# Edge counts of a four-layer GNN: one-column PSUM clears, and each window stored in two halves

### Which function is being tuned?

```python
def _segment_sum(src, seg, n):
    return jax.ops.segment_sum(src, seg, n)
# L0
aggr = jax.ops.segment_sum(x[src], dst, num_segments=x.shape[0])
h = aggr @ W_rel + b_rel + x @ W_root
# L1
agg = jax.ops.segment_sum(h[edge_src], edge_dst, num_segments=N) * inv_deg
return h @ W_self.T + agg @ W_neigh.T + b
```

### What was edited?

The clears of an epoch from the third on write one column (column 511 of each bank) instead of 500; the first two epochs clear all 512. What earlier epochs left in blocks that an epoch doesn't add to stays in PSUM, and is copied to the window with the rest. The shared block is therefore read back only where the epoch begins in the block in which the last one ended, and otherwise from a block of zeros behind the window (one block wider buffers). Three small VectorE operations and one small DMA find this out. Each store is two DMAs, of partitions 0 to 63 and 64 to 127, each with a semaphore of its own, and each waits for the same half of the window before.

```diff
@@ -268,7 +268,8 @@
         far = iota_si[:, :].bitcast(F32)
         b0 = tmp(early, "epoch_block", [1, EPOCHS])
         odd = tmp(early, "odd_epochs", [EPOCHS, 1])
-        joint = tmp(early, "epoch_steps", [EPOCHS, SLOTS], F16)
+        joint = tmp(early, "epoch_steps", [EPOCHS, SLOTS + 2], F16)
+        carried, begun_new = tmp(early, "carried_from", [EPOCHS, 1]), tmp(early, "block_is_new", [EPOCHS, 1])
         jr, turns = tmp(early, "step_slot", [EPOCHS, STEPS_OF]), tmp(early, "slot_bank", [EPOCHS, STEPS_OF])
         s_tabin, s_dlast, s_raw = Dma(sem("s_tabin")), Dma(sem("s_dst_last")), Dma(sem("s_raw_weights"))
         s_rowed, s_joint = Dma(sem("s_step_rows")), Dma(sem("s_epoch_firsts"))
@@ -314,6 +315,7 @@
         V.did(V.after().memset(ones16[:, :], 1.0))
         V.did(V.after().memset(centre[:, :], -(WD - 1) / 2.0))
         blocked = V.did(V.after().memset(bs[:, :], 1.0))
+        no_last = V.did(nc.vector.memset(joint[0:1, SLOTS:SLOTS + 2], 0.0))
 
         ios = A.did(A.after(sio).activation(iota_s[:, :], iota_si[:, :], ACT.Copy))
         A.did(A.after(io).activation(iota[:, :], iota_i[:, :], ACT.Copy))
@@ -370,6 +372,10 @@
         nc.sync.wait_ge(*s_rowed.now())
         s_joint.did(nc.sync.dma_start(joint[:, 0:STEPS_OF],
                                       step_row[0:1, 0:STEPS].rearrange("a (e k) -> (a e) k", k=STEPS_OF)))
+        nc.sync.wait_ge(*no_last)
+        s_joint.did(nc.sync.dma_start(joint[1:EPOCHS, SLOTS:SLOTS + 2],
+                                      step_row[0:1, 0:STEPS].rearrange("a (e k) -> (a e) k", k=STEPS_OF)
+                                      [0:EPOCHS - 1, STEPS_OF - 2:STEPS_OF]))
         s_joint.did(nc.sync.dma_start(joint[:, STEPS_OF:SLOTS],
                                       step_row[0:1, STEPS:STEPS + EPOCHS].rearrange("a (e k) -> (a e) k", k=1)))
         s_par.did(nc.sync.dma_start(wrel[:, :, :], a["L3_gnn_w1"].rearrange("r d e -> d r e")))
@@ -463,8 +469,12 @@
                 copied = A.did(nc.scalar.activation(twice, twice.bitcast(I32), ACT.Copy))
                 V.need(s_joint.now(), idn)
                 V.did(nc.vector.tensor_scalar(jr[:, :], joint[:, 0:STEPS_OF], joint[:, 0:1], None, ALU.subtract))
-                V.did(nc.vector.tensor_scalar(steprow[:, STEPS_OF:SLOTS], joint[:, 0:1], joint[:, STEPS_OF:SLOTS],
+                V.did(nc.vector.tensor_scalar(carried[:, :], joint[:, 0:1], joint[:, STEPS_OF:SLOTS],
                                               float(CELLS), ALU.subtract, ALU.mult))
+                V.did(nc.vector.tensor_scalar(begun_new[:, :], joint[:, 0:1], joint[:, SLOTS + 1:SLOTS + 2], None, ALU.subtract))
+                V.did(V.after().scalar_tensor_tensor(out=begun_new[:, :], in0=carried[:, :], scalar=-float(SPANNED * CELLS),
+                                                     in1=begun_new[:, :], op0=ALU.add, op1=ALU.mult))
+                V.did(V.after().tensor_tensor(steprow[:, STEPS_OF:SLOTS], carried[:, :], begun_new[:, :], ALU.subtract))
                 V.did(V.after().tensor_scalar(turns[:, :], jr[:, :], float(SLOTS // 4), None, ALU.is_ge))
                 for q in (2, 3):
                     V.did(V.after().scalar_tensor_tensor(out=turns[:, :], in0=jr[:, :], scalar=float(q * SLOTS // 4),
@@ -736,7 +746,7 @@
 
         early.close()
         build = ExitStack()
-        filled = [tmp(build, "adj_window", [P, SPANNED * CELLS]), arena[:, 0:SPANNED * CELLS]]
+        filled = [tmp(build, "adj_window", [P, (SPANNED + 1) * CELLS]), arena[:, 0:(SPANNED + 1) * CELLS]]
         G.need(V.now(), T.now(), A.now())
         wiped = [G.did(nc.gpsimd.memset(filled[j][:, SLOTS * CELLS * (1 - j):], 0.0)) for j in (0, 1)]
         G.need(copied)
@@ -752,7 +762,7 @@
         relled = G.did(G.after().tensor_tensor(relf, dstf[:, :, :],
                                                dstf[:, :, 0:1].to_broadcast([P, KT, P]), ALU.subtract))
         s_seg = Dma(sem("s_segments"))
-        s_adj = sem("s_adj_stored")
+        s_adj, s_adj_high = sem("s_adj_stored"), sem("s_adj_high_stored")
         root_n = sem("s_first_root")
         s_held = [Dma(sem("s_chunk0")), Dma(sem("s_chunk1"))]
         held = [None, arena[:, :].rearrange("p (b h w) -> p b h w", h=HI, w=WD)]
@@ -780,7 +790,7 @@
             places = []
             for v in loaded:
                 places += [v % 0x10000, v // 0x10000]
-            return [nc.s_assert_within(v, 0, (SPANNED - 1) * CELLS if k % SLOTS == STEPS_OF else 4096 - CELLS,
+            return [nc.s_assert_within(v, 0, SPANNED * CELLS if k % SLOTS == STEPS_OF else 4096 - CELLS,
                                        skip_runtime_bounds_check_because="made on the chip") for k, v in enumerate(places)]
 
         def places_of_epochs(first, stop):
@@ -796,8 +806,8 @@
                 if e > 1:
                     nc.tensor.wait_ge(eout_n, e - 1)
                 for j in range(4):
-                    nc.tensor.matmul(half[:, j * 512:j * 512 + SLOTS // 4 * CELLS], zeros[:, 0:P],
-                                     zeros[:, 0:SLOTS // 4 * CELLS], start=True, stop=False)
+                    lo, n = (j * 512 + 511, 1) if e > 1 else (j * 512, 512)
+                    nc.tensor.matmul(half[:, lo:lo + n], zeros[:, 0:P], zeros[:, 0:n], start=True, stop=False)
                 nc.tensor.wait_ge(ehot_n, e + 1)
                 places = place.pop(e)
                 for k in range(STEPS_OF):
@@ -808,13 +818,15 @@
                                          start=False, stop=False)
                 m.then_inc(estep_n, 1)
                 for j in range(1 if e else 0, 4):
-                    m = nc.tensor.matmul(half[:, j * 512:j * 512 + 1], zeros[:, 0:P], zeros[:, 0:1], start=False, stop=True)
+                    m = nc.tensor.matmul(half[:, j * 512 + 511:j * 512 + 512], zeros[:, 0:P], zeros[:, 0:1], start=False, stop=True)
                 if e == 0:
                     T.need(regged)
                     place.update(places_of_epochs(0, 2))
                     place.update(places_of_epochs(2, GROUP))
                 if e:
                     nc.tensor.wait_ge(eout_n, e)
+                    if e == 1:
+                        T.need(*wiped)
                     m = nc.tensor.matmul(half[:, 0:CELLS], ident[:, :],
                                      filled[(e - 1) // GROUP % 2][:, bass.ds(places[STEPS_OF], CELLS)],
                                      start=False, stop=True)
@@ -833,6 +845,7 @@
                     nc.scalar.wait_ge(*wiped[1])
                 elif w:
                     nc.scalar.wait_ge(s_adj, 16 * (w - 1))
+                    nc.scalar.wait_ge(s_adj_high, 16 * (w - 1))
                 for g in range(GROUP):
                     e = w * GROUP + g
                     if e == 1:
@@ -857,14 +870,17 @@
                 first = nc.sync.value_load(windowrow[0:1, w:w + 1], min_val=0, max_val=KT * P * CELLS)
                 if w == WINDOWS - 1:
                     nc.sync.wait_ge(s_adj, 16 * w)
+                    nc.sync.wait_ge(s_adj_high, 16 * w)
                     nc.sync.wait_ge(ebuilt_n, GROUP * w + 1)
-                    load_blocks(0, 1, 0, SPANNED)
+                    load_blocks(0, 1, 0, SPANNED + 1)
                 nc.sync.wait_ge(eout_n, GROUP * (w + 1))
-                if w:
-                    nc.sync.wait_ge(s_adj, 16 * w)
-                nc.sync.dma_start(adj[:, bass.ds(first, SPANNED * CELLS)], filled[w % 2][:, :]).then_inc(s_adj, 16)
+                for stored, lo in ((s_adj, 0), (s_adj_high, P // 2)):
+                    if w:
+                        nc.sync.wait_ge(stored, 16 * w)
+                    nc.sync.dma_start(adj[lo:lo + P // 2, bass.ds(first, SPANNED * CELLS)],
+                                      filled[w % 2][lo:lo + P // 2, 0:SPANNED * CELLS]).then_inc(stored, 16)
                 if w == EARLY_AT:
-                    load_blocks(0, 1, SPANNED, CHUNK)
+                    load_blocks(0, 1, SPANNED + 1, CHUNK)
                 if w == 3:
                     nc.sync.wait_ge(*relled)
                 if 3 <= w < 3 + KT:
@@ -898,6 +914,7 @@
         held[0] = tmp(dense, "adj_chunk", [P, CHUNK, HI, WD])
         dsum = B1T[:, NP - DST:NP].rearrange("p (b w) -> p b w", w=WD)
         nc.sync.wait_ge(s_adj, 16 * WINDOWS)
+        nc.sync.wait_ge(s_adj_high, 16 * WINDOWS)
         nc.sync.wait_ge(eout_n, EPOCHS)
         nc.sync.wait_ge(ehot_n, EPOCHS)
         nc.sync.wait_ge(ebuilt_n, EPOCHS)
```

### What does the profiler show before the change?

The page is one execution under the profiler, slowest core; times in us unless marked ns, Lnnn a source line. Parts: engine busy times, 40 slices in busy tenths (PEclk is TensorE's granted clock), DMA queues, the critical chain, the costliest instruction groups (busy, mean ns, idle before and its releaser), DMA issues.

```text
span 4052.8 us, 41747 instructions
## 1 busy us (share of the span) xinstructions
PE 2984.1 (74%) x12193; PEld 1963.2 (48%) x12193; DVE 1898.4 (47%) x4179; ACT 721.4 (18%) x1959; POOL 2354.8 (58%) x2464
## 2 busy tenths in 40 slices
PE   6888999978888888885766666666686666666666
PEld 4666455556566666654433443434343344343334
DVE  7776875588888888886411111111131111111111
ACT  4552010024344344443200000000020000000000
POOL 3000000067777777772377777777747777777776
PEclk8888999989999899997755555555585555555555
DMA  5778564554444444540422222112242222221212
GB/s 185 304 301 333 226 247 185 213 133 112 113 118 116 113 112 117 117 112 14 156 52 53 53 53 53 53 52 53 52 164 52 53 53 53 52 53 53 53 52 64
DMA packets 237828, 456.10 MB, mean 113 GB/s; under 512 B 64678, under 2 KB 184420, under 8 KB 232236
## 3 DMA queue, kind: packets, MB, share of 16 engines
q1 hardware_dynamic: 159820, 291.46, 20.1%
q0 software_dynamic: 77792, 161.98, 16.2%
HBM read 336.69 MB, written 116.52 MB: 112 GB/s over the span
## 4 chain that ended last, share of the span: by engine, by line
POOL 55%; PE 20%; issue 18%; DVE 3%; ACT 2%; DMA 2%; SPq 0%; ACTq 0%; DVEq 0%; POOLq 0%
POOL edge_buffers L657 37%; POOL round_buffers L1276 17%; PE sums L925 10%; PE sums L807 3%; PE sums L799 2%; PE sums L1790 2%; PE sums L818 1%; ACT chunk_and_window L843 1%; ACT adj_window L843 0%; PE sums L1398 0%; DMA chunk_and_window<-adj 0%; POOL scale_t L1649 0%; DVE logits L1475 0%; PE sums L1102 0%; DMA adj<-chunk_and_window 0%
## 5 line engine op out<-in xcount | busy, mean ns | idle before, releaser
L657 POOL DMA_INDIRECT edge_buffers<-rel_table,relidx x1612 | 1531.5, 950 | 569.4 <-issue 490.7
L685 PE MATMUL sums<-edge_buffers 128*128 128x128 f32 x3224 | 1253.8, 495 | 746.8 <-DMA edge_buffers<-rel_table,relidx 742.8
L685 PEld LDWEIGHTS sums<-edge_buffers 128*128 128x128 f32 x3224 | 801.8, 310 | 1201.9 <-issue 1200.5
L668 DVE TENSOR_SCALAR edge_buffers<-iota,rel 128x128 f32<-128x128 f32 x1612 | 334.0, 298 | 1641.3 <-PE sums L685 1641.3
L1276 POOL DMA_INDIRECT round_buffers<-xs_t,srcs x806 | 763.5, 947 | 549.1 <-DMA xs_t<-round_buffers 303.7
L716 ACT ACTIVATE trio<-sums,c_L_b 128x256 f32<-128x256 f32 (+1 forms) x16 | 8.0, 502 | 2015.8 <-PE sums L691 2015.8
L1320 PE MATMUL sums<-round_buffers,ident 128*128 128x408 f32 x620 | 279.9, 535 | 33.1 <-DMA round_buffers<-xs_t,srcs 29.3
L1323 PEld LDWEIGHTS sums<-round_buffers 128*128 128x128 f32 x1612 | 243.2, 197 | 76.7 <-issue 66.4
L1420 ACT ACTIVATE trio<-sums 128x128 f32 x806 | 224.3, 278 | 278.6 <-PE sums L1398 208.5
L1081 POOL IOTA trio<- 128x806 int32 x1 | 0.8, 805 | 457.1 <-ACT H L598 457.1
L1398 PE MATMUL sums<-round_buffers 128*128 128x128 f32 x1612 | 243.4, 302 | 3.0 <-DVE round_buffers L1481 2.0
(11 more groups left out here) (335 smaller groups left out, 2881.4 us busy)
## 6 DMA issues: line engine op xcount, KB each, us to landing
round_buffers<-xd_t SPq DMA_DIRECT2D x806, 68.0 KB
chunk_and_window<-adj SPq DMA_DIRECT2D x9, 5600.0 KB, 16.8
adj_chunk<-adj SPq DMA_DIRECT2D x8, 5600.0 KB, 16.1
adj<-adj_window SPq DMA_DIRECT2D x11, 3850.0 KB, 11.5
adj<-chunk_and_window SPq DMA_DIRECT2D x10, 3850.0 KB, 12.4
edge_buffers<-rel_table,relidx POOLq DMA_INDIRECT x1612, 2.5
rel_table<-table_stages SPq DMA_DIRECT2D x50, 512.0 KB, 2.7
round_buffers<-xs_t,srcs POOLq DMA_INDIRECT x806, 2.6
```

What stands on the lines that cost most here:

```text
L657: nc.gpsimd.indirect_dma_start(slot(t), None, table[:, :], bass.IndirectOffsetOnAxis(ap=index[:, t:t + 1], axis=0)).then_inc(slot_sem(t), 16)
L668: made = nc.vector.tensor_scalar(round_hots(i)[:, k, :], iota[:, :], rel[:, t:t + 1], None, ALU.is_equal)
L685: added = nc.tensor.matmul(sums[:, bass.ds(place[k], P)], slot(t), round_hots(i)[:, k, :], start=False, stop=False)
```

### How fast was the old version?

| quantity | before |
|---|---|
| time, median of 3 runs | 4053.75 us |
| profiled execution, its own time | 4054.06 us |
| its span in the trace | 4052.8 us |
| TensorE matmul busy | 2984.1 us (74%) |
| VectorE busy | 1898.4 us (47%) |
| ScalarE busy | 721.4 us (18%) |
| GpSimd busy | 2354.8 us (58%) |
| steps of the epochs, L807 | 1596 matmuls, 126.4 us busy |
| clears of the epochs, L799 | 336 matmuls, 103.6 us busy |
| copies to the windows, L843 | 84, 154.7 us busy |

### Faster or slower?

The kernel now needs 2.7% more time.

The changed kernel takes 4164.0 us (median of 9 runs; 10 runs of the kernel before beside it have 4053.09 us). The ratio is 1.027, with a 95% interval of 1.0260 to 1.0281: 111 us slower. One of the nine runs, of 10804 us, is far outside all others and is not in the ratio.

A forecast was written before the change was run, and what follows sets the result against it. In the edge count, the copy-and-carry loop was taken to set the pace inside a window, with clears counting where one begins. 4053.75 - 16 (windows) + 1 (start) = about 4039 us, range 4025 to 4050 us.

The forecast's parts named there:

- the one on the stores: Window stores in the edge count: off the path save the last but one; same bytes in halves, so nothing counted.
- stand for 2.4 us: Where a window begins: TensorE has stood for 2.4 us, its sequencer loading registers, before clears and steps follow in series.
- The gain of the clears: Window beginnings and second epochs in the edge count: twenty windows times 0.8 us make 16 us less.
- the 0.6 us forecast: First epoch of a window: clears and steps take 0.3 to 1.0 us less, 0.6 us in the mean.
- the 2.1 us forecast: Steps at the beginning of a window: 2.1 us, after 0.25 us of clears, in place of 2.7 to 3.4 us together.
- long clears hide the slow issue of the steps: Steps at a window's beginning: the sequencer seems to need some 0.11 us for each, which long clears hide.
- the clears are not in the loop of copy and shared block: Inside a window: copy and shared block set the pace, clears are outside that loop, so those epochs stay at 2.6 us.
- The 0.2 us for the second epoch: Second epoch of a window, often still at 1.2 GHz: some 0.2 us more gained.
- The strongest way to the other side: Edge count: less work keeps TensorE at 1.2 GHz, takes back the gain and adds 10 us: 4064 us; chance of slower 0.07.
- slower issue: Term of the strongest way to the other side: adds as much again as the slower shared block in some 60 epochs.
- The small operations and the DMA at the start: Start of the kernel: the extra DMA and three small operations cost about 1 us.
- what the edge count loses reaches the end: Edge count to end of kernel: all that is gained should reach the end, since the multiplication follows in series.

### Why was the prediction wrong?

The prediction was 4039 us, 15 us faster; the kernel took 4164.0 us in place of 4053.1 us, 2.7% slower.

**The main cause: each store out of one half of the partitions.** The failed step is the one on the stores: that they lie off the path and move the same bytes in halves, so that nothing is counted for them. Out of partitions 0 to 63, and then 64 to 127, the DMA engines moved 227 GB/s of busy time in place of 415, and a window's store took 21.9 us from its first issue to its last landing in place of 12.4 us. So stores were still in flight when TensorE's sequencer loaded its registers for the next window. The prediction had TensorE stand for 2.4 us there, and left that as it was. The 42 register loads took 151.6 us in place of 57.1 us, the longest 6.37 us in place of 1.38 us. That is 94.5 us of the 102 us that the edge count lost, and a window came to 19.2 us in place of 14.1 us. The stores themselves were the last thing waited for only at the end of the stage. At the beginning of a window, ScalarE could have used its buffer 1.5 us or more before TensorE had a block ready.

With one store put back and all else of the change kept, the kernel took 4052.7 us beside 4055.4 us of the kernel before, and the register loads 57.3 us. With the halved stores alone in the kernel before it took 4169.4 us, and the loads 147.5 us. With halves of even and odd partitions in place of low and high ones it took 4053.4 us, at 415 GB/s of busy time, and the loads 57.5 us. So it is neither the number of transfers, nor the second semaphore, nor the clears, but which partitions a half holds.

The Trainium skill, "SBUF — State Buffer", section "Door 1: The DMA port swizzle (why `[64,N]` ≈ `[32,N]`)", gives a reason for the two rates: bit 6 of the partition's number picks one of two sets of eight DMA ports, so partitions 0 to 63 reach eight of sixteen, and its asymptote for eight is about 218 GB/s, for sixteen 436. The rates agree roughly: the low and high halves moved 216 GB/s with the engines 95% busy (227 GB/s of busy time), and whole windows 415 GB/s of busy time. The section "Can I just issue two DMAs to hit both halves?" says of two concurrent ones, one at partition 0 and one at 64, that they serialize, and the 216 GB/s of two halves in flight together agree. It also calls one transfer over all 128 partitions the only way to all ports; here halves of even and odd partitions moved 415 GB/s of busy time, and the measurement decides. No run here shows the ports themselves; that even and odd partitions are fast is what the map would have, since either set holds partitions below and above 64.

**The gain of the clears: sized at 16 us, and nearly all given back.** With one store the first copy of a window came 5.34 us after the last of the window before, against 6.04 us: 0.70 us less, near the 0.6 us forecast. The steps behind the short clears took 2.27 us in most windows, a little more than the 2.1 us forecast, so the reading that long clears hide the slow issue of the steps held. What failed is the sentence that the clears are not in the loop of copy and shared block, so that those epochs stay at 2.6 us. They are not in it, but they kept the clock up. Without them the granted clock between 80 and 320 us was 0.55 in place of 0.86 (with one store and wide clears in every epoch it was 0.86 again), the shared block's matmuls took 0.75 us in place of 0.46, and the copies of the third and fourth epoch came 2.81 and 2.88 us after the one before, in place of 2.60 and 2.63. That is 0.46 us a window given back. The 0.2 us for the second epoch came out as 0.06. The net is 0.3 us a window; the multiplication began 3.9 us earlier (348.7 us against 352.6), and the time of the kernel can't be told from that before (ratio 0.9985 to 1.0004).

The Trainium skill, "TensorE: Matmul & The Clock Gate", section "What's actually happening", says that the clock is set by how busy the array has been recently. The rows agree in direction: with clears of one column in place of 500 around the same steps, the granted clock was 0.55 in place of 0.86.

**The strongest way to the other side** was this clock, with 4064 us: in some 60 epochs the shared block takes 0.27 us longer, and slower issue adds as much again. By these terms alone the price is 32 us on top of 4039 us, which makes 4071 us, so the sum was off as well. Its mechanism came true, and its price was too high. It took hold in two epochs of a window, slower issue added nothing that shows (2.88 us between copies in place of 2.59 is what the matmuls grew by), and it took back the gain and added nothing. The halved store, which did the damage, was not among the rivals.

**What held.** The small operations and the DMA at the start cost nothing that shows: with one store and wide clears the kernel took 4060.5 us beside 4059.2 us. And what the edge count loses reaches the end (102 us when the multiplication begins, 106 us of the span).

**What stays open.** Why the register loads slow down is not shown. They were long where stores of low and high halves were in flight. In the kernel before they stayed at 1.36 us where a load into all partitions kept the DMA engines busy at 428 GB/s. No run has them in the middle of a store of 128 partitions, or of even and odd ones, which had nearly landed by then. So whether the low rate of the halves slows the loads, or only the longer time in flight brings the two together, is open; a run with the register loads moved away from the store would tell.

Wide clears in only the third and fourth epoch brought the clock to 0.80, and some windows to 13.4 us, but in 8 of 18 the slow stretch reached into the third epoch and its wide clears, and the time stayed as before (1.0004, interval 0.9995 to 1.0013). That the clock takes the gain back is shown by the distances of the copies; whether some other order of clears would keep the gain was not tried.

### What carries over to other kernels?

Before a transfer is split, ask which partitions each part holds, not only how many bytes: halves cut at partition 64 moved at 227 GB/s, halves of even and odd partitions at 415. A transfer that nothing waits for can still be in the way of what runs beside it: price it at its new length, and look what it will overlap with, the loads of an engine's registers among them. When a profile shows an engine standing on "issue", ask for its sequencer's own instructions at that line: here they held the 94.5 us. Work that a matmul engine does off the path may hold its clock up; before taking it away, price the matmuls that are on the path at 1.2 GHz.

### What did the runs show that was not expected?

- Two transfers in flight, one of partitions 0 to 63 and one of 64 to 127, did not add up to the rate of one of 128: 216 GB/s with the engines 95% busy, against 299 GB/s at 72%.
- A load of a sequencer's registers out of SBUF is not of a fixed price: 1.36 to 1.38 us in all 42 of the kernel before, and up to 6.37 us with halved stores in flight.
- Nineteen steps at the beginning of a window took 2.23 to 2.44 us without long clears ahead of them, at either clock, and 1.79 us behind long clears at 1.2 GHz. So there the issue of the steps sets their time, and not the array.
- With one store the share of time in which TensorE was busy between 80 and 320 us hardly fell (189.07 us in place of 196.49), yet the clock went from 0.86 to 0.55. The same matmuls last longer at the lower clock, so busy time in such a row does not foretell the clock.
